# Quarter-array keys and scores in the first attention, with loads, folds and exponentials in another order

## The chip, the cores and the metric

The kernel runs on the 8 NeuronCores of one Trainium2 chip. Each core has its own engines: PE (TensorE, matrix products), DVE (VectorE), ACT (ScalarE), POOL (GpSimd) and SP, whose queue issues most loads. All cores run the same program on different sequences and exchange nothing. The metric is the device time of the slowest core in microseconds (us); three runs of the kernel before gave 127.28 us as the median (126.8 to 127.89).

## The reference

The input x is 32 sequences of 64 tokens and 256 channels; a context of the same length has 64 channels. Two layers follow one another, each an attention over the context and a feed-forward block:

```
x = x + tanh(g_xattn[0]) * attn0(layernorm(x), ctx, ctx)    # RMS norm, RoPE, 16 query heads of 16, 4 key heads, causal softmax
x = x + tanh(g_ffn[0])   * moe(layernorm(x))                # router over 8 experts, top 2, gelu(gate) * up, down
x = x + tanh(g_xattn[1]) * attn1(layernorm(x), ctx)         # latent attention: products of several weight matrices
x = x + tanh(g_ffn[1])   * ffn(layernorm(x))                # weights rounded to fp8, silu(gate) * up, down
```

In attn0 head h of the queries meets key head h // 4, so the 4 query heads of a group share one key head of 16 channels. In the experts every token goes through all 8 experts and the results are weighted by the router's combination (0 for those not chosen).

## The kernel before

Each core holds 4 sequences, 256 tokens, as two tiles t of 128 tokens (two sequences b each). There is no loop on the chip: the program is a fixed list of instructions for each engine, written out by hand in the engine's own block, and semaphores tie the lists together. The order of the calls in a block is the order of work; an engine that waits holds up everything behind it in its list. All loads go through SP's list, which waits too: a load of experts 4 to 7 waits until its place in the ring of 4 buffers is free (the gate and up part for `s_gu`, the down part for `s_dn`).

**First attention.** POOL makes the roped keys `k_roped`, ACT repeats them (`repeat_keys`, L788, 4 instructions, one half of the rows zeroed by a 0/1 scale so that a 128-row product has two sequences' keys side by side), DVE makes `pair_rstd` (L522), PE's `keysT` (L1001) multiplies the two, 4 products for each t, and `keys` (L797) on ACT, or L539 on DVE for half of tile 1, writes the 4 masked copies into `k_blockdiag`. `queriesT` (L1007) transposes the queries; `queries0` (L804) writes them into a block-diagonal tile that POOL zeroed at the start (L403). `scores(t, j)` (L1013 the causal mask in bf16, L1015 two fp32 products with 256 columns) fills one bank of 8 heads. DVE then takes `maximum` (L544) and `shift` (L549), ACT the exponential (L809), PE transposes the probabilities (`probsT_`, L1024), ACT and DVE copy them (L813, L554), PE multiplies by the values (`heads_`, L1033), `headsT_`, `project0`, and DVE adds the result and normalises. An fp32 product is two MATMUL records in the trace, a bf16 one is one. `keep_busy` (L1114) are products of zeros that nobody reads; the numbers in `WARM` say how many stand at each place.

**Folds.** The weights of the second attention are multiplied with each other ahead of it, in 12 folds: `fold_a1` (0, 1), `fold_a2` (2, 3), `fold_m` (4 to 7), `fold_out` (8 to 11). They are pieces of PE work that depend on weights alone; each is read out by ACT (L830) and, from 4 on, by DVE (L572), and they stand in PE's list between other work. `FOLD_AT = {1: 4, 3: 5, 5: 6}` puts folds 4, 5 and 6 behind the gate and up products of experts 2, 4 and 6; fold 7 stands behind the last expert.

**Experts.** For each expert, `up(e)` on PE (L1170, 24 products) needs the weights split in a high part (ACT, L836, `weights_high`) and a low part (POOL, L433, `low`), `gelu` (ACT, L876), `product_e` (DVE, L648), `down(e)` (L1181, 4 fp32 products with 256 columns), `mix` (DVE, L655). Between them DVE and ACT round the last block's weights to fp8 in nine pieces (L577, L582, L587; L883, L888). On ACT, `weights_high(e + 4)` stands ahead of the overflow step that DVE's `fp8` waits for and ahead of the next `gelu`.

**Second attention.** `queries` (L1207), `scores1` (L1216), `maximum1`, `shift1`, `exps1` (L924), `normalise`, `probsT_1` (L1223), `context` (L1228), `project1` (L1235); then the fp8 block (L1281, L1287).

## Time and profile before

| what | value |
|---|---|
| median of 3 runs | 127.28 us (126.8 to 127.89) |
| the profiled execution | 126.78 us, of it 124.4 us between the first and the last instruction of the slowest core (core 2) |
| PE busy | 115.3 us (93%), 866 instructions |
| DVE, ACT, POOL busy | 91.0 (73%), 64.0 (51%), 44.5 (36%) us |
| loads | 19.54 MB, mean 157 GB/s |

```profile
PE   5989998999899999999979999999998999999980
DVE  0679894457575927991599999977489988885861
ACT  4066654532579329521655362774579687014730
PEclk9999999999999999999999999999999999999999
DMA  4999999999999992979398910000000000000002
```

These are lines of part 2 of the page: the span in 40 slices of 3.1 us, each digit the busy share in tenths; PEclk is the clock that PE was granted, 9 for full speed. The first attention fills slices 2 to 11, the experts 11 to 25, the second attention 26 to 35, the last block the rest. PE is at 9 nearly everywhere, DVE and ACT have holes, and the DMA engines are busy for the first half and then alternate.

In the timelines that follow, a row is: start, busy time, engine, line, operation, what is written and read, the shape, the number of records merged in the row, and in brackets the idle time ahead of it with what ended it. Records on PE overlap a little, so the distance of two rows' starts is the better price of the first.

### The profile page before, as it was taken

How to read it: one execution, taken by the hardware profiler on the slowest of the kernel's cores; microseconds unless marked ns; L12 is line 12 of the kernel's file. 1: busy time of each engine (PE TensorE's matmuls, PEld its weight loads, DVE VectorE, ACT ScalarE, POOL GpSimd, SP SyncE). 2: the span in 40 equal slices, each digit the busy share in tenths (PEclk: the TensorE clock that was granted, in tenths of full speed). 3: DMA queues.
4: the chain of work that ended last, by engine and by line, in shares of the span. 5: the costliest groups of instructions: out<-in, count | busy, mean ns of one | idle time of the engine just before them, and what ended most of it. 6: DMA issues, size and time to landing. Idle time of an engine off the chain costs nothing.

```text
span 124.4 us, 2327 instructions; the slowest of 8 cores (122.2 to 124.4 us)
## 1 busy us (share of the span) xinstructions
PE 115.3 (93%) x866; PEld 96.0 (77%) x868; DVE 91.0 (73%) x233; ACT 64.0 (51%) x123; POOL 44.5 (36%) x49
## 2 busy tenths in 40 slices
PE   5989998999899999999979999999998999999980
PEld 2355787886799999999959997879983659749970
DVE  0679894457575927991599999977489988885861
ACT  4066654532579329521655362774579687014730
POOL 5547300080525999940789800000038200000001
PEclk9999999999999999999999999999999999999999
DMA  4999999999999992979398910000000000000002
GB/s 77 187 323 302 284 331 334 342 312 334 314 323 343 315 270 95 189 217 292 117 246 250 302 79 0 0 8 0 0 0 0 5 0 0 0 0 0 5 0 84
DMA packets 5050, 19.54 MB, mean 157 GB/s; under 512 B 560, under 2 KB 1328, under 8 KB 4400
## 3 DMA queue, kind: packets, MB, share of 16 engines
q1 hardware_dynamic: 4896, 19.27, 52.4%
q8 instruction: 7, 0.11, 0.4%
q10 hardware_dynamic: 144, 0.13, 0.3%
q14 instruction: 3, 0.02, 0.1%
HBM read 19.13 MB, written 0.26 MB: 156 GB/s over the span
## 4 chain that ended last, share of the span: by engine, by line
PE 39%; issue 25%; DVE 17%; DMA 12%; ACT 2%; SPq 1%; POOL 1%; POOLq 1%; DVEq 0%; ACTq 0%
DMA expert_raw<-in_experts 7%; PE bank L1170 7%; DMA early_inputs<-in_early 5%; PE bank L1207 5%; DVE x_res L655 3%; PE bank L1033 3%; PE bank L1015 3%; PE bank L1181 3%; PE bank L1069 2%; DVE k_repeated L582 2%; PE bank L1067 2%; PE bank L1047 2%; PE bank L1024 2%; PE bank L1001 2%; DVE k_repeated L577 2%
## 5 line engine op out<-in xcount | busy, mean ns | idle before, releaser
L433 POOL TENSOR_TENSOR expert_lo<-expert_raw,expert_hi 128x512 fp32r<-128x512 f32 x16 | 23.8, 1511 | 26.5 <-ACT expert_hi L836 17.9
L1181 PE MATMUL bank<-expert_raw,layer_weights 128*128 128x256 f32 x64 | 15.4, 384 | 1.2 <-issue 1.2
L1170 PE MATMUL bank<-yT_hi,expert_hi 128*128 128x256 f32 x64 | 14.1, 302 | 0.0
L1181 PEld LDWEIGHTS bank<-expert_raw,layer_weights 128*128 128x128 f32 x64 | 11.6, 190 | 3.0 <-issue 1.7
L836 ACT ACTIVATE expert_hi<-expert_raw 128x1024 fp32r<-128x1024 f32 x8 | 8.4, 1052 | 9.4 <-DMA expert_raw<-in_experts 9.4
L1170 PE MATMUL bank<-yT_hi,expert_lo 128*128 128x256 f32 x64 | 12.8, 281 | 0.0
L1170 PE MATMUL bank<-yT_lo,expert_hi 128*128 128x256 f32 x64 | 12.7, 280 | 0.0
L1114 PE MATMUL bank<-zeros_bf 128*128 128x512 bf16 x39 | 11.3, 442 | 1.4 <-POOL zeros_bf L401 1.3
L1170 PEld LDWEIGHTS bank<-yT_hi,expert_hi 128*128 128x128 f32 x64 | 10.2, 189 | 0.3
L587 DVE SCALAR_TENSOR_TENSOR ffn_w<-q_blockdiag 128x512 fp32r<-128x512 f32 x5 | 4.7, 930 | 7.1 <-ACT q_blockdiag L888 7.0
L1170 PEld LDWEIGHTS bank<-yT_lo,expert_hi 128*128 128x128 f32 x64 | 9.8, 188 | 0.0
L1170 PEld LDWEIGHTS bank<-yT_hi,expert_lo 128*128 128x128 f32 x64 | 9.8, 188 | 0.0
L336 POOL TENSOR_TENSOR probs<-probs,score_max 128x512 f32<-128x512 f32 x2 | 2.1, 1042 | 21.1 <-ACT probs L944 21.1
L1114 PEld LDWEIGHTS bank<-zeros_bf 128*128 128x128 bf16 x40 | 4.3, 111 | 6.5 <-issue 2.7
L465 POOL TENSOR_TENSOR y<-y,x_res 128x256 f32<-128x256 f32 x1 | 0.7, 723 | 23.9 <-DVE y L770 23.9
L648 DVE TENSOR_TENSOR layer_weights<-q_cos_sin,bank 128x256 f32<-128x256 f32 x16 | 6.5, 410 | 1.5 <-ACT q_cos_sin L876 1.5
L1091 PEld LDWEIGHTS bank<-a1T_a,layer_weights 128*128 128x128 f32 x64 | 7.6, 192 | 0.1
L1091 PE MATMUL bank<-a1T_a,layer_weights 128*128 128x64 f32 x64 | 7.6, 271 | 0.0
L655 DVE SCALAR_TENSOR_TENSOR x_res<-bank,comb,x_res 128x256 f32<-128x256 f32 x16 | 7.0, 472 | 0.1
L1235 PE MATMUL bank<-layer_folded 128*128 128x256 f32 x48 | 6.3, 291 | 0.0
L1235 PEld LDWEIGHTS bank<-layer_folded 128*128 128x128 f32 x48 | 5.9, 192 | 0.5 <-issue 0.5
L876 ACT ACTIVATE q_cos_sin<-bank 128x256 f32<-128x256 f32 x16 | 5.3, 372 | 1.0 <-PE bank L1170 1.0
(172 smaller groups left out, 263.1 us busy)
## 6 DMA issues: line engine op xcount, KB each, us to landing
expert_raw<-in_experts SPq DMA_DIRECT2D x8, 512.0 KB, 12.7
layer_weights<-in_layer SPq DMA_DIRECT2D x2, 1536.0 KB, 14.1
layer_weights<-in_layer SPq DMA_DIRECT2D x1, 2560.0 KB, 13.6
ffn_raw<-in_ffn SPq DMA_DIRECT2D x3, 768.0 KB, 18.9
layer_weights<-in_layer SPq DMA_DIRECT2D x2, 1024.0 KB, 18.9
expert_raw<-in_experts SPq DMA_DIRECT2D x8, 256.0 KB, 10.5
next_inputs<-in_next SPq DMA_DIRECT2D x1, 528.0 KB, 13.0
kv_in<-in_kv SPq DMA_DIRECT2D x1, 512.0 KB, 24.0
```

Source lines behind the costliest of these rows:

```text
L433: G.tensor_tensor(wlo[:, e % RING, cols], raw[:, e % RING, cols], whi[:, e % RING, cols].bitcast(FP32), ALU.subtract).then_inc(s_wl, 1)
L587: V.scalar_tensor_tensor(ffn_piece(ffw, n), f8c[n % 2], 0.0, f8t[n % 2], ALU.mult, ALU.add).then_inc(s_q8, 1)
L648: V.tensor_tensor(act_[:, e % 2, f], gl[:, f], ps_u[e % 2][f], ALU.mult).then_inc(s_ac, 1)
L655: V.scalar_tensor_tensor(x[:, t], ps_d[e][t], comb[:, t, e:e + 1], x[:, t], ALU.mult, ALU.add).then_inc(s_mix, 1)
L836: A.activation(whi[:, e % RING], raw[:, e % RING, EPARTS[0]], ACT.Copy).then_inc(s_wh, 1)
L876: A.activation(gl[:, f], ps_g[e % 2][f], ACT.Gelu).then_inc(s_gl, 1)
L1091: last = mm(ps_fold[i][:, n * DCTX:(n + 1) * DCTX], wq[:, h, c * P:(c + 1) * P], a2[:, h // 2, (h % 2) * DCTX:(h % 2 + 1) * DCTX], start=T ...
L1114: mm(bank[bank_i][:], zeros[:, 0:P], zeros[:], start=True, stop=True)
L1170: last = mm(dst, ww[:, c, o:o + P], yy[:, c], start=(j + c == 0), stop=(j == 2 and c == CT - 1))
L1181: last = mm(ps_d[e][t], act_[:, e % 2, f, t * P:(t + 1) * P], w[:, f], start=(f == 0), stop=(f == 1))
L1207: last = mm(ps_qt[i][:, (q % 2) * TOK:(q % 2 + 1) * TOK], w[:, c, q * P:(q + 1) * P], yy[:, c], start=(j + c == 0), stop=(j == 2 and c == ...
L1235: last = mm(ps_y1[t], cc[:, t, q], w[:, q], start=(j + q == 0), stop=(j == 2 and q == NP - 1))
```

## The change

- **Keys.** The repeated keys are written once, without zeroed halves (`repeat_keys`, one ACT instruction instead of four). `keysT` makes 16 products of 64 rows by 64 columns instead of 8 of 128 by 128, in an order that goes round the four quarters of the array (rows of sequence b, columns of either side).
- **Key copies.** All eight are ACT's; DVE's two (L539) are gone. The first of tile 1's stands ahead of `queries0(0)`.
- **Queries.** `queries0` is one copy of 128 x 512 instead of two of 64 rows, POOL's zeroing (L403) is gone.
- **Scores.** `scores(t)` makes a whole tile at once: 4 mask products and 8 key products in the quarters, in place of 2 and 4 on the full array. Row halves write different banks.
- **Rope tables.** The two products that make `cos_sin_qw` are DVE's instead of POOL's.
- **Padding.** `WARM` is 18, 8, 2, 2, 5, 13, 2 (with the fourth used twice) where it was 18, 4, 3, 13, 2: 12 more zero products, all in the first attention.
- **Order.** `heads_(0)` stands behind `probsT_(1)` and DVE's `shift(1, 1)` ahead of both probability copies; two products of fold 3 move behind `up(0)`; fold 6 leaves the expert loop and stands behind `down(7)`, fold 7 is cut in two around the transpose of tile 1; fold 8 stands behind `scores1`; in ACT's list `exps1(0, 0)` passes `queries(3)` and the folds and `spread_(8)` move.
- **Loads.** The last four experts' parts and `ffn(2)` are issued in another order.

```diff
-WARM = 18, 4, 3, 13, 2
+WARM = 18, 8, 2, 2, 5, 13, 2
...
+    keys4 = krep[:].rearrange("p t g b n d -> p (t g b n d)")[:, 0:NT * KVH * GQ * HD].rearrange("p (t g n) -> p t g n", t=NT, g=KVH)
+    kblock = kbd[:].rearrange("p t g n k -> p t (g n k)").rearrange("p t (x i n k) -> p t x i n k", x=2, i=2, n=GQ)
...
-    ps_k = [bank[6 + t][:, 0:KVH * S].rearrange("p (g n) -> p g n", g=KVH) for t in range(NT)]
+    ps_k = [banks[:, 6:8, t * 2 * S:(t + 1) * 2 * S].rearrange("p x (i n) -> p x i n", i=2) for t in range(NT)]
...
-    FOLD_AT = {1: 4, 3: 5, 5: 6}
+    FOLD_AT = {1: 4, 3: 5}
...
-            expert(4)
-            expert(5)
+            expert(4, (0,))
             ffn(2)
-            expert(6)
-            expert(7)
+            expert(5, (0,))
+            expert(4, (1,))
+            expert(6, (0,))
+            expert(5, (1,))
+            expert(7, (0,))
+            expert(6, (1,))
+            expert(7, (1,))
...
-            G.memset(qbd[:], 0.0).then_inc(s_q0, 1)
...
-            def keysT(t):
-                pe.wait_ge(s_krep, 2 * (t + 1))
-                pe.wait_ge(s_ep, t + 1)
-                for g in range(KVH):
-                    last = mm(ps_k[t][:, g], krep[:, t, g].rearrange("p b n d -> p (b n d)"), epair[:, t], start=True, stop=True)
+            def keysT():
+                pe.wait_ge(s_krep, 1)
+                for t in range(NT):
+                    pe.wait_ge(s_ep, t + 1)
+                    for i in range(2):
+                        for g, b, side in ((2 * i, 0, 0), (2 * i, 1, 1), (2 * i + 1, 0, 1), (2 * i + 1, 1, 0)):
+                            rows, to = slice(64 * b, 64 * b + 64), slice(64 * side, 64 * side + 64)
+                            last = mm(ps_k[t][to, b, i], keys4[rows, t, g], epair[rows, t], start=True, stop=True)
                 last.then_inc(s_kT, 1)
...
-            def scores(t, j):
-                pe.wait_ge(s_qbd, 2 * (t + 1))
-                pe.wait_ge(s_kba, GQ + t * GQ // 2)
-                mm(ps_s[t][j], mask[:, 0:P], mask[:, P:P + 512], start=True, stop=False, skip_group_check=True)
-                for g in (2 * j, 2 * j + 1):
-                    last = mm(ps_s[t][j][:, (g % 2) * 256:(g % 2 + 1) * 256], qbd[:, t, g],
-                              kbd[:, t, g].rearrange("p n k -> p (n k)"), start=False, stop=True, skip_group_check=True)
+            def scores(t):
+                pe.wait_ge(s_qbd, t + 1)
+                pe.wait_ge(s_kba, GQ * (t + 1))
+                tiles = ((0, 0), (1, 1), (0, 1), (1, 0))
+                for r, b in tiles:
+                    rows, to = slice(64 * r, 64 * r + 64), slice(64 * b, 64 * b + 64)
+                    mm(ps_s[t][r][to], mask[rows, 64 * r:64 * r + 64], mask[rows, P:P + 512], start=True, stop=False, skip_group_check=True)
+                for i in range(2):
+                    for r, b in tiles:
+                        rows, to = slice(64 * r, 64 * r + 64), slice(64 * b, 64 * b + 64)
+                        last = mm(ps_s[t][r][to, i * 256:(i + 1) * 256], qbd[rows, t, 2 * i + (r ^ b), to],
+                                  kblock[rows, t, b, i].rearrange("p n k -> p (n k)"), start=False, stop=True, skip_group_check=True)
                 last.then_inc(s_sc, 1)
...
```

PE's list in the first attention, from `keysT` to the first `heads_`. Before:

```order
L1001 MATMUL bank<-pair_rstd,k_repeated 128x64 x8
L1114 MATMUL bank<-zeros_bf 128x512 x4
L1007 MATMUL bank<-early_inputs,probs 128x128 x4
L1114 MATMUL bank<-zeros_bf 128x512 x3
L1013 MATMUL bank<-identity_mask_bf 128x512
L1015 MATMUL bank<-k_blockdiag,q_blockdiag 128x256 x2
...
L1024 MATMUL bank<-early_inputs,probs 128x128 x8
L1067 MATMUL bank<-layer_weights 128x128
L1069 MATMUL bank<-layer_weights 64x128 x2
L1033 MATMUL bank<-next_inputs,probsT 64x34 x16
L1024 MATMUL bank<-early_inputs,probs 128x128 x8
```

The same place now:

```order
L1008 MATMUL banks<-pair_rstd,k_repeated 64x64 x16
L1131 MATMUL banks<-zeros_bf 128x512 x8
L1014 MATMUL banks<-early_inputs,probs 128x128 x4
L1131 MATMUL banks<-zeros_bf 128x512 x2
L1025 MATMUL banks<-identity_mask_bf 64x512 x4
L1029 MATMUL banks<-k_blockdiag,q_blockdiag 64x256 x8
...
L1131 MATMUL banks<-zeros_bf 128x512 x5
L1038 MATMUL banks<-early_inputs,probs 128x128 x8
...
L1131 MATMUL banks<-zeros_bf 128x512 x2
L1038 MATMUL banks<-early_inputs,probs 128x128 x8
L1049 MATMUL banks<-next_inputs,probsT 64x34 x16
```

Products are twice as many and half as tall and wide, zero products stand at four places instead of two, and the second tile's transposes come ahead of the first tile's `heads_`.

PE's list behind the last expert (`down` of experts 6 and 7 is the first row), with the transposes of the normalised x (L1108). Before:

```order
L1181 MATMUL bank<-expert_raw,layer_weights 128x256 x8
L1091 MATMUL bank<-a1T_a,layer_weights 128x64 x8
L1108 MATMUL bank<-early_inputs,y 128x128 x4
L1101 MATMUL bank<-layer_weights 64x256 x4
L1207 MATMUL bank<-yT_hi,layer_folded 128x256 x4
```

And now:

```order
L1197 MATMUL banks<-expert_raw,layer_weights 128x256 x8
L1107 MATMUL banks<-a1T_a,layer_weights 128x64 x8
L1125 MATMUL banks<-early_inputs,y 128x128 x2
L1107 MATMUL banks<-a1T_a,layer_weights 128x64 x5
L1125 MATMUL banks<-early_inputs,y 128x128 x2
L1107 MATMUL banks<-a1T_a,layer_weights 128x64 x3
L1224 MATMUL banks<-yT_hi,layer_folded 128x256 x4
```

Two folds of eight products fill the place where one fold of eight and `fold_out(8)` (L1101) stood.

ACT's list in the second attention, from the third copy of the queries to the second copy of the probabilities. Before:

```order
L888 ACTIVATE k_repeated<-k_repeated 128x512
L919 ACTIVATE k_blockdiag<-bank 128x512
L883 ACTIVATE q_blockdiag<-ffn_raw 128x512
L924 ACTIVATE probs<-probs,rstd_layer 128x512
L944 ACTIVATE probs<-bank 128x512 x2
L924 ACTIVATE probs<-probs,rstd_layer 128x512 x2
L830 ACTIVATE layer_folded<-bank 128x512 x2
L924 ACTIVATE probs<-probs,rstd_layer 128x512
L928 ACTIVATE probsT<-bank 128x512
L830 ACTIVATE layer_folded<-bank 128x512
L928 ACTIVATE probsT<-bank 128x512
```

And now:

```order
L889 ACTIVATE k_repeated<-k_repeated 128x512
L925 ACTIVATE probs<-probs,rstd_layer 128x512
L920 ACTIVATE k_blockdiag<-banks 128x512
L945 ACTIVATE probs<-banks 128x512 x2
L925 ACTIVATE probs<-probs,rstd_layer 128x512 x2
L831 ACTIVATE layer_folded<-banks 128x512
L925 ACTIVATE probs<-probs,rstd_layer 128x512
L831 ACTIVATE layer_folded<-banks 128x512 x2
L929 ACTIVATE probsT<-banks 128x512
L831 ACTIVATE layer_folded<-banks 128x512
L929 ACTIVATE probsT<-banks 128x512
```

Folds 9 and 10 stand behind the last exponential instead of ahead of it, and fold 8 has come in ahead of it.

## Rows read from the trace of the kernel before

**Rows 1.** The spans and granted clocks of the cores.

```profile
core 2: 124.4 us, clock 1.000
core 7: 124.3 us, clock 1.000
```

**Rows 2.** Timeline of PE, core 2, the first attention (columns as told above).

```profile
7.94 2.00 PE L1001 MATMUL bank<-pair_rstd,k_repeated 128*128 128x64 f32 x16 [0.50 <-DMA early_inputs<-in_early]
...
12.32 0.38 PE L1013 MATMUL bank<-identity_mask_bf 128*128 128x512 bf16 x1 [0.27 <-issue]
12.54 1.02 PE L1015 MATMUL bank<-k_blockdiag,q_blockdiag 128*128 128x256 f32 x4
...
17.91 1.09 PE L1024 MATMUL bank<-early_inputs,probs 128*128 128x128 f32 x8
...
19.98 1.82 PE L1033 MATMUL bank<-next_inputs,probsT 128*64 128x34 f32 x32 [0.39 <-DVE probsT L554]
...
26.59 0.38 PE L1067 MATMUL bank<-layer_weights 128*128 128x128 f32 x2
...
28.92 0.49 PE L1067 MATMUL bank<-layer_weights 128*128 128x128 f32 x2
...
32.73 0.60 PE L1108 MATMUL bank<-early_inputs,y 128*128 128x128 f32 x4
```

**Rows 3.** Timeline of DVE, core 2, the first attention.

```profile
8.64 0.84 DVE L526 SCALAR_TENSOR_TENSOR q_cos_sin<-x_res,mean_var,cos_sin_qw 128x256 f32<-128x256 f32 x1 [0.76 <-POOL cos_sin_qw L416]
...
13.60 0.69 DVE L544 TENSOR_REDUCE score_max<-bank 128x8 f32<-128x512 f32 x1 [0.19 <-PE bank L1015]
...
17.77 0.68 DVE L544 TENSOR_REDUCE score_max<-bank 128x8 f32<-128x512 f32 x1
```

**Rows 4.** Timeline of ACT, core 2, the first attention.

```profile
9.08 1.57 ACT L797 ACTIVATE k_blockdiag<-bank,early_inputs 128x256 f32<-128x256 f32 x4 [0.87 <-PE bank L1001]
...
19.04 0.60 ACT L813 ACTIVATE probsT<-bank 128x512 f32<-128x512 f32 x1 [0.42 <-PE bank L1024]
```

**Rows 5.** Timeline of PE, core 2, later: column-halved products.

```profile
81.48 1.08 PE L1101 MATMUL bank<-layer_weights 128*64 128x256 f32 x8
...
86.95 1.09 PE L1216 MATMUL bank<-kv_blockdiag,k_blockdiag 128*64 128x128 f32 x16
```

**Rows 6.** Timelines of SP, ACT and DVE, core 2, around expert 6's load.

```profile
50.06 10.40 SPq L367 DMA_DIRECT2D expert_raw<-in_experts  x4
...
58.75 1.06 ACT L836 ACTIVATE expert_hi<-expert_raw 128x1024 fp32r<-128x1024 f32 x1 [4.88 <-DMA expert_raw<-in_experts]
...
60.36 1.36 DVE L587 SCALAR_TENSOR_TENSOR ffn_w<-q_blockdiag 128x512 fp32r<-128x512 f32 x1 [3.81 <-ACT q_blockdiag L888]
```

**Rows 7.** Timeline of PE, core 2, the experts.

```profile
63.87 1.97 PE L1181 MATMUL bank<-expert_raw,layer_weights 128*128 128x256 f32 x8 [0.92 <-issue]
68.51 1.89 PE L1091 MATMUL bank<-a1T_a,layer_weights 128*128 128x64 f32 x16
70.24 1.95 PE L1181 MATMUL bank<-expert_raw,layer_weights 128*128 128x256 f32 x8
...
77.00 1.97 PE L1181 MATMUL bank<-expert_raw,layer_weights 128*128 128x256 f32 x8 [0.24 <-issue]
```

**Rows 8.** Timelines of ACT and PE, core 2, the second attention.

```profile
95.54 0.72 ACT L924 ACTIVATE probs<-probs,rstd_layer 128x512 f32<-128x512 f32 x1
...
97.21 0.60 ACT L928 ACTIVATE probsT<-bank 128x512 f32<-128x512 f32 x1
...
97.86 0.70 PE L1228 MATMUL bank<-probsT,kv_blockdiag 128*128 128x512 f32 x1
```

**Rows 9.** Timelines of DVE and PE on core 7, its start and its last experts.

```profile
7.68 0.63 DVE L123 SCALAR_TENSOR_TENSOR rsqrt_steps<-rsqrt_steps 128x2 f32<-128x2 f32 x1
...
9.54 1.97 PE L1001 MATMUL bank<-pair_rstd,k_repeated 128*128 128x64 f32 x16 [2.06 <-DVE pair_rstd L522]
...
74.94 3.89 PE L1181 MATMUL bank<-expert_raw,layer_weights 128*128 128x256 f32 x16
```

134 lines of the change are left out of this document (67 added, 67 removed).

## The prediction

> **What bounds the kernel now.** I read the cores first: core 2 and core 7 end within 0.1 us of each other, both at a granted clock of 1.000 [rows 1], so both must gain, or nothing does. Then the timeline of PE. From the first `heads_` at 19.98 [rows 2] to the end of the experts PE's rows follow one another; the only holes in core 2's expert stretch are 0.92 us and 0.24 us ahead of two `down` products [rows 7]. So there the list of PE's work is the time, and what counts is what is taken out of that list. Ahead of 19.98 it is a chain through all engines: the keys' product starts at 7.94, when the early inputs land; ACT copies keys from 9.08 [rows 4]; scores start at 12.32 [rows 2]; DVE takes the first maximum at 13.60 and the fourth at 17.77 [rows 3]. Behind the experts PE mostly waits for normalisations and exponentials.
>
> The loads are late once: expert 6's gate and up part is issued at 50.06 and ACT starts on it at 58.75 after 4.88 us of idling; the overflow step behind it in ACT's list is late, and DVE idles 3.81 us until 60.36 [rows 6]. DVE's arrears then make the holes in PE.
>
> **The first attention, step by step (core 2).** No row shows four products at once, only two in the column halves: 8 with 128 columns take about 1.02 (busy 1.09), 4 with 256 columns about 1.02 (1.08) [rows 5]. One fp32 product of 256 columns on the full array is 0.43 (L1015: 4 records, 0.86 to 1.02 [rows 2]). So two halves cost 0.255 a product, 0.59 of one after another. Bounds for a quarter product: 0.43/4 = 0.11 below, 0.43 above. I apply the 0.59 a second time, for the row halves: 0.35, or 0.15 for a product of 256 columns. A mask product, 0.22 by the starts of L1013 and L1015 [rows 2], becomes 0.08. `scores(t)` is then 8 x 0.15 + 4 x 0.08 = 1.5 us, against 2 x (0.22 + 0.86) = 2.2 now. A key product has few columns and costs its weights: the nearest row is L1033, 16 products with 64 columns of weights in 1.82, 0.114 each [rows 2]; times 0.59 is 0.067, and 16 make 1.1 us, against 1.9 now. Bounds 0.5 and 1.8.
>
> Now the chain. Keys 7.94 to 9.0. Eight paddings at 0.22: PE is free at 10.8, `queriesT(0)` costs 0.6 as the four transposes of L1108 do [rows 2], 11.4. DVE makes the rope tables itself, two products of 256 elements at up to 0.47 from 7.9 on; it has been idle then, waiting for POOL, and starts L526 at 8.64 [rows 3], so this is free, covered by that wait. ACT: five key copies at 1.57/4 = 0.39 [rows 4] from 9.1 give 11.1; one copy of 512 elements, 0.60 [rows 4], 12.0. Scores 12.05 to 13.55, first maximum at 13.6: **exactly where it is now**. The one ACT repeat of the keys ends before the inputs land and costs nothing.
>
> DVE: a maximum and a shift take (17.77 - 13.60)/3, about 1.35 without the wait in it [rows 3]. Four pairs end at 19.0, the exponential (0.72 [rows 8]) at 19.8. PE: ACT's three other key copies, `queriesT(1)` 13.55 to 14.15, `queries0(1)` 14.8, `scores(1)` to 16.35, five paddings 17.45, `probsT_(0)` 1.05 (L1024 [rows 2]) 18.5, two pieces of fold 0 at 0.6 (0.38 of L1067 and two halves like L1216's 0.13) 19.7, two paddings 20.15, `probsT_(1)` 21.2. `heads_(0)` starts at 21.2 instead of 19.98. From there to the transposes of y PE's list takes 12.75 now (19.98 to 32.73 [rows 2]); `probsT_(1)` (1.05) and two products of fold 3 (0.5, half of L1015's row) are out of it: 11.2, so 32.4, **0.3 earlier**. The 0.5 comes back behind `up(0)`: 0.2 later at `up(1)`. The twelve added paddings, 2.6 us of PE, are what eats the gain of the scores; without them the chain would be bound by the exponentials.
>
> **The experts.** Fold 6 leaves: 1.73 us (68.51 to 70.24 [rows 7]). Loads: `ffn(2)` and expert 6's part no longer stand behind `down(1)`'s wait. The part is issued near 45 instead of 50.06, with the same 8.7 us of transfer it lands near 54, where ACT comes to it. DVE's 3.81 us hole goes and with it its arrears, so PE's 0.92 and 0.24 go: 1.16 on core 2. `ffn(2)` now stands ahead of expert 5's part; ACT's next work there waits for DVE in any case, so up to 3 us are covered. Core 7 has only 3.89 - 2 x 1.8 = 0.3 to win here [rows 9]. Sum at the end of `down(7)`: 0.2 - 1.73 - 1.16 = -2.7 (core 7: -1.8).
>
> Behind `down(7)` PE has fold 6 (1.73), five products of fold 7 (1.1), three more (0.65) and transposes (0.45), 3.9 us, where 3.8 with waits stood: 0.1 to 0.2 back. `fold_out(8)`, 1.0, goes to the place behind `scores1`.
>
> **The second attention.** The exponential of the last part starts at 95.54 and takes 0.72 [rows 8]. Now ACT has folds 9, 10, 11 and two probability copies behind it, five at 0.5 to 0.6: 98.8, when `context` can start; today it starts at 97.86 [rows 8]. That is 0.8 lost (0 if PE's waits ahead take it, 1.0 at most, the whole fold). The earlier `exps1(0, 0)` wins nothing: DVE's next maximum waits for scores. It delays `queries(3)` by half a microsecond, inside that 0.8.
>
> **Sum.** Core 2: -2.7 + 0.2 + 0.8 = -1.7. Core 7 starts its keys late, at 9.54, since POOL's rope products slowed DVE's short steps (0.63 where 0.16 is usual); with them gone its keys start some 0.8 earlier [rows 9]: -0.8 - 1.8 + 1.0 = -1.6. The profiled run's 126.78 gives 125.1. It lies 0.5 under the median of 127.28, which gives 125.6. I forecast **125.3 us**.
>
> **Weighed against the Trainium skill.** First the rows: two halves cost 0.59, not 0.50 [rows 5]. "TensorEngine Tiling (Array Packing)", Tiling Modes, says that tiles load weights and multiply in parallel; four quarters would then cost a quarter, and the sum would be that of the second case below. On the other side the rows show L1067 at 0.49 after column-halved products and 0.38 after full ones [rows 2]. The same section says that a change of the tiling mode drains the engine, which would be the third case.
>
> **The cases.**
> - *As worked out*: 125.3, own range 124.4 to 126.2, chance 0.42.
> - *Fuller overlap*: keys 0.5, scores 1.1. Scores would start 0.4 and end 0.8 earlier, `heads_(0)` starts at 20.0, 1.2 earlier: 124.1. For it: small products have most to hide. Against it: 0.59. Chance 0.16.
> - *A drain at each change of shape*: 0.49 - 0.38 = 0.11 at six changes, five of them on the path: 0.55 more, 125.8. Chance 0.10.
> - *The load still comes late*: the queue moves no more than it does now, expert 6 lands past 57, PE keeps its 1.16: 126.4. Chance 0.10.
> - *Quarters overlap in columns only*: `scores` 8 x 0.255 + 4 x 0.13 = 2.6, keys 1.8. First maximum at 15.4, `scores(1)` ends at 19.2, `heads_(0)` at 24.0: 2.8 more, 128.1. Chance 0.10.
> - *Slower: the quarters run one after another.* `scores` is 8 x 0.43 + 4 x 0.22 = 4.3 us, twice on PE's way. First maximum at 17.1, `scores(1)` done at 22.7, `heads_(0)` at 27.5 instead of 21.2: 131.6. It decides as soon as `scores(t)` takes over some 2.8 us. Against it: the column halves do overlap. Chance 0.07.
> - *Nothing gained*: the paddings and the second attention's 0.8 eat it all, 127.3. For it: 2.6 us of padding, core 7's small holes. Chance 0.05.
>
> **How the numbers follow.** A measurement of this kernel tells 1% from no change; that is 126.0 and 128.6. Faster: 0.38 of the first case, the second, 0.08 of the third: 0.62. Slower: the sixth and 0.03 of the fifth: 0.10. Within 1%: 0.28. The range, 123.8 to 127.4, leaves out the fifth and the sixth case and a little at the low end, some 0.19.
>
> **What would show it.** Key products 1.1 us from first to last start, `scores` 1.5, the first maximum 5.7 us behind the start of the keys; `heads_(0)` near 21; PE without holes from there to `down(7)`; ACT's work on expert 6 before 55; no eight fold products between experts 6 and 5; `context` 0.8 later, counted from `queries`. The forecast is wrong if `scores` exceeds 2 us, if a core that started late keeps its delay, or if the granted clock falls below 1.000 where PE now waits.

## The result

The changed kernel takes 125.59 us in the median of 4 runs (125.33 to 125.76); the kernel before, run beside it, 127.38 (126.8 to 127.89). The ratio is 0.986, with a 95% interval of 0.981 to 0.991: faster, by 1 to 2%. A later series of 6 runs on another occasion gave 0.982 (0.979 to 0.986). The profiled execution took 125.72 us, of it 123.6 us on the slowest core, which is now core 7; core 2 takes 123.1. Before, these two cores took 124.3 and 124.4 [rows 1].

All rows in this part are from the changed kernel, its columns those of the timelines before. First the spans:

```profile
core 1: 122.2 us, clock 1.000
core 2: 123.1 us, clock 1.000
core 7: 123.6 us, clock 1.000
```

PE on core 7, from the keys to the first `heads_` (L1131 are the paddings, L1008 the keys, L1014 the transposed queries, L1025 and L1029 mask and scores, L1038 the transposed probabilities, L1049 `heads_`):

```profile
8.40 0.69 PE L1008 MATMUL banks<-pair_rstd,k_repeated 64*64 64x64 f32 x32 [1.36 <-DMA early_inputs<-in_early]
9.03 1.90 PE L1131 MATMUL banks<-zeros_bf 128*128 128x512 bf16 x8
...
12.18 0.41 PE L1025 MATMUL banks<-identity_mask_bf 64*64 64x512 bf16 x4 [0.30 <-issue]
12.39 1.06 PE L1029 MATMUL banks<-k_blockdiag,q_blockdiag 64*64 64x256 f32 x16
13.38 0.66 PE L1014 MATMUL banks<-early_inputs,probs 128*128 128x128 f32 x4
...
19.47 0.60 PE L1131 MATMUL banks<-zeros_bf 128*128 128x512 bf16 x2
19.91 1.04 PE L1038 MATMUL banks<-early_inputs,probs 128*128 128x128 f32 x8
20.88 1.67 PE L1049 MATMUL banks<-next_inputs,probsT 128*64 128x34 f32 x29
```

By the starts, the keys take 9.03 - 8.40 = 0.63 us (1.9 before) and `scores(0)` 13.38 - 12.18 = 1.20 (2.2 before). Both replace rows of [rows 2]. The same core's experts 4 and 5, ACT, DVE and PE:

```profile
47.72 1.06 ACT L837 ACTIVATE expert_hi<-expert_raw 128x1024 fp32r<-128x1024 f32 x1 [5.75 <-DMA expert_raw<-in_experts]
49.33 1.43 DVE L593 SCALAR_TENSOR_TENSOR ffn_w<-q_blockdiag 128x512 fp32r<-128x512 f32 x1 [4.40 <-ACT q_blockdiag L889]
52.00 1.06 ACT L837 ACTIVATE expert_hi<-expert_raw 128x1024 fp32r<-128x1024 f32 x1 [0.52 <-DMA expert_raw<-in_experts]
52.89 1.97 PE L1197 MATMUL banks<-expert_raw,layer_weights 128*128 128x256 f32 x8 [0.95 <-issue]
```

Expert 6's part (ACT starts on it at 55.72) is waited for no longer; on core 2 of the kernel before that wait was the 4.88 us of [rows 6]. But now ACT waits 5.75 us for expert 4's part, its overflow step stands behind that wait, DVE idles 4.40, and PE has a new hole of 0.95 us ahead of `down(2)`. Before, ACT could start on expert 4 at 46.28 on this core.

**The sections of PE's list.** The rest of the analysis measures five distances between starts in PE's timeline: K, the first key product; H, the first `heads_`; Y, the first transpose of y for the experts; Q, the first `queries` product; F, the first product of the last block. From H on, a section without a wait for a load has the same length on every core and in every kernel that does not change it, within 0.05 us; so the smallest value is read as the length of the list (the floor, in what follows), and what stands over it, the excess, is a wait. The floor still holds short waits that every core has. K to H, in which DVE's chain counts too, varies a little more.

| section | before, 8 cores | changed, 8 cores | changed, later run |
|---|---|---|---|
| K (start of keys) | 7.48 to 9.54 | 7.97 to 8.61 | 7.62 to 8.46 |
| K to H | 11.69 to 12.04 | 12.41 to 12.80 | 12.40 to 12.43 |
| H to Y | 12.75 | 11.07 | 11.07 |
| Y to Q | 47.97 to 49.77 | 47.33 to 48.81 | 47.31 to 48.24 |
| Q to F | 29.62 | 30.36 | 30.36 |
| F to PE's end | 8.79 | 8.78 | 8.78 |

The floor of Y to Q falls by only 0.64 (47.97 to 47.33), though a fold of 1.73 us has left it. Two products of fold 3 have come into it (0.44), the first router product waits longer for ACT's copy of the transposed y (0.61 on core 3 against 0.35 on core 5 of the kernel before), and behind `down(7)` the list is 3.97 us (75.44 to 79.41, core 3) where it was 3.56 (76.68 to 80.24, core 5 before).

Read for core 2: K to Y 24.79 before and 23.80 now, Y to Q 49.77 and 48.62, Q to F 29.62 and 30.36; that is -1.0, -1.15 and +0.75, and the span falls by 1.3. For core 7: K 1.14 earlier, K to Y -0.9, Y to Q +0.1 (the fold is gone and the new hole has come), Q to F +0.75; with a final store that ends 0.45 later after PE than before, the span falls by 0.7. What delays that last store is not shown.

### The profile page after: what moved, and what is told of

The parts are those of the page before. It is cut to its first block, busy times and chain, and to the rows that moved or that the text cites. A ratio compares the mean times of both kernels' runs of the same rounds, so it can differ in the third digit from the quotient of the medians.

```text
span 123.6 us, 2412 instructions; the slowest of 8 cores (122.1 to 123.6 us)
## 1 busy us (share of the span) xinstructions
PE 113.6 (92%) x916; PEld 93.6 (76%) x916; DVE 90.4 (73%) x233; ACT 63.3 (51%) x120; POOL 41.3 (33%) x46
## 4 chain that ended last, share of the span: by engine, by line
PE 63%; issue 21%; DMA 5%; DVE 4%; ACT 1%; POOL 1%; SPq 1%; POOLq 1%; DVEq 0%
PE banks L1186 18%; PE banks L1197 11%; PE banks L1107 6%; DMA early_inputs<-in_early 5%; PE banks L1224 5%; PE banks L1131 3%; PE banks L1049 3%; PE banks L1085 2%; PE banks L1083 2%; PE banks L1063 2%; PE banks L1233 2%; PE banks L1095 2%; DVE score_max L706 2%; PE banks L1038 1%; DVE prob_sum L712 1%
## 5 line engine op out<-in xcount | busy, mean ns | idle before, releaser
L1197 PE MATMUL banks<-expert_raw,layer_weights 128*128 128x256 f32 x64 | 15.1, 382 | 0.9 <-issue 0.9
L1131 PE MATMUL banks<-zeros_bf 128*128 128x512 bf16 x52 | 14.2, 418 | 1.3 <-POOL zeros_bf L412 1.3
L1186 PE MATMUL banks<-yT_hi,expert_hi 128*128 128x256 f32 x64 | 14.1, 302 | 0.0
L1197 PEld LDWEIGHTS banks<-expert_raw,layer_weights 128*128 128x128 f32 x64 | 11.6, 190 | 2.4 <-issue 1.1
L1186 PE MATMUL banks<-yT_hi,expert_lo 128*128 128x256 f32 x64 | 12.8, 281 | 0.0
L1186 PE MATMUL banks<-yT_lo,expert_hi 128*128 128x256 f32 x64 | 12.7, 280 | 0.0
L1131 PEld LDWEIGHTS banks<-zeros_bf 128*128 128x128 bf16 x52 | 5.2, 105 | 7.5 <-issue 2.8
L1186 PEld LDWEIGHTS banks<-yT_hi,expert_hi 128*128 128x128 f32 x64 | 10.2, 189 | 0.3
L1186 PEld LDWEIGHTS banks<-yT_lo,expert_hi 128*128 128x128 f32 x64 | 9.8, 188 | 0.0
L1186 PEld LDWEIGHTS banks<-yT_hi,expert_lo 128*128 128x128 f32 x64 | 9.8, 188 | 0.0
L1107 PE MATMUL banks<-a1T_a,layer_weights 128*128 128x64 f32 x64 | 7.7, 271 | 0.0
```

The costliest lines, as they stand in the source:

```text
L1107: last = mm(ps_fold[i][:, n * DCTX:(n + 1) * DCTX], wq[:, h, c * P:(c + 1) * P], a2[:, h // 2, (h % 2) * DCTX:(h % 2 + 1) * DCTX], start=T ...
L1131: mm(bank[bank_i], zeros[:, 0:P], zeros[:], start=True, stop=True)
L1186: last = mm(dst, ww[:, c, o:o + P], yy[:, c], start=(j + c == 0), stop=(j == 2 and c == CT - 1))
L1197: last = mm(ps_d[e][t], act_[:, e % 2, f, t * P:(t + 1) * P], w[:, f], start=(f == 0), stop=(f == 1))
```

## The experiments

All start from the changed kernel. Ratios are against the kernel before, run on the same chip beside each; that kernel's median was 126.76 to 126.92 in these series, so the ratio and not the time is to be compared with the first result. The expectations give times that count from 125.6; they are read as differences to the changed kernel. It was run again (the first row) beside the last three kernels only, so the others are compared with it by their ratios; the difference of two ratios is known to some 0.6 us. Three kernels that only change how the quarters are used ran once each and have no row: 125.97 us (one quarter after another), 124.70 (neighbouring quarters) and 130.62 (a quarter repeated).

| kernel | median us | ratio, interval | K to H | Y to Q | Q to F |
|---|---|---|---|---|---|
| changed, later | 124.49 | 0.982 (0.979 to 0.986) | 12.40 to 12.43 | 47.31 to 48.24 | 30.36 |
| `ffn(2)` later | 124.22 | 0.981 (0.977 to 0.985) | 12.42 | 47.32 to 47.34 | 30.36 |
| old loads | 126.17 | 0.996 (0.993 to 0.998) | 12.40 to 12.66 | 47.40 to 49.99 | 30.36 |
| no paddings | 126.09 | 0.993 (0.989 to 0.997) | 11.84 to 15.51 | 47.32 to 47.75 | 30.36 |
| old folds | 125.01 | 0.987 (0.983 to 0.991) | 12.40 to 12.48 | 48.70 to 48.83 | 29.61 |
| second order | 124.50 | 0.982 (0.979 to 0.986) | 12.40 to 12.48 | 47.32 to 48.56 | 30.58 |
| rope on POOL | 124.72 | 0.984 (0.980 to 0.988) | 12.40 to 12.88 | 47.33 to 47.70 | 30.36 |
| context first | 124.15 | 0.980 (0.977 to 0.984) | 12.41 to 12.58 | 47.32 to 47.82 | 30.33 |
| moved pads | 124.19 | 0.979 (0.976 to 0.983) | 11.84 to 12.54 | 47.33 to 48.62 | 30.34 |

### The loads

> Only `ffn(2)` moves, from ahead of expert 5's gate and up part to behind it. Theory (the transfer issued right behind expert 4's part takes part of its rate): ACT starts on expert 4 about 1.0 us earlier on every core (core 7: 46.7 instead of 47.72), the hole ahead of down(2) (0.95 on core 7, 1.26 on core 5) goes, and the time falls by 0.7 to 1.0 us against the changed kernel's 125.6, to 124.7. Rival 1 (expert 4's part is late for want of a later issue or of other traffic such as ffn(1)): the start stays at 47.7 and nothing moves. Rival 2 (the delay only passes on): expert 4 is earlier, but expert 5's or expert 6's part lands later and a hole of the same size stands ahead of another down product; time 125.6.

```diff
             expert(4, (0,))
-            ffn(2)
             expert(5, (0,))
+            ffn(2)
             expert(4, (1,))
```

ACT starts on expert 4 at 45.67 on core 7 and the hole is gone from all eight cores. That alone would confirm the theory, so it needed a control.

> The changed kernel unaltered, run beside the three below. The traces so far give the same floor in every kernel with its parts (keys to heads_ 12.41 us, heads_ to transposes 11.07, transposes to queries 47.32, queries to context 16.11); what varies is the hole ahead of down(2) (0 to 1.5 us). Theory (the hole is a race between two loads and comes and goes with the run): the floors repeat, some cores show the hole and some do not, time 124.8 to 125.6. Rival (the hole is fixed by the program): it stands on the same cores (0, 2, 5, 6, 7) with the same lengths.

Unaltered, the changed kernel here has it on cores 5 and 2 alone (Y to Q 0.92 and 0.37 over the floor). Core 5, ACT and PE:

```profile
46.90 1.06 ACT L837 ACTIVATE expert_hi<-expert_raw 128x1024 fp32r<-128x1024 f32 x1 [5.48 <-DMA expert_raw<-in_experts]
52.07 1.97 PE L1197 MATMUL banks<-expert_raw,layer_weights 128*128 128x256 f32 x8 [0.68 <-issue]
```

The hole is no fixed property of the program: by the excess of Y to Q it was on six cores in the first trace (0.77 to 1.49 us on cores 0, 2, 5, 6 and 7, 0.34 on core 4), on two here. The theory of the race holds. What decides is when the load lands against PE's own position. In these two traces the excess of Y to Q over 47.32 is ACT's start on expert 4 less Y less 14.6 us: 15.77 and 1.18 on core 7 of the first trace (47.72 - 31.95), 15.51 and 0.92 here on core 5, 13.85 and nothing on core 7 here. The start itself has a mean over the cores of 46.3 before, 47.3 in the first trace of the changed kernel, 45.8 here and 45.3 with `ffn(2)` later. Seven more traces of kernels below that keep this order of loads have means of 45.2 to 45.9 (no paddings 45.3, old folds 45.6, second order 45.9, rope tables 45.7, the three kernels on the quarters 45.2 to 45.8), and the two later ones with `ffn(2)` moved 45.4 and 45.7. So no effect of the move on the landing is shown, and the ratios 0.981 and 0.982 don't tell the two orders apart. Nor does the move remove the hole: in the moved-pads kernel, in which `ffn(2)` stands later too, core 7 shows one again. Core 7 of that kernel, ACT and PE:

```profile
46.76 1.06 ACT L837 ACTIVATE expert_hi<-expert_raw 128x1024 fp32r<-128x1024 f32 x1 [5.57 <-DMA expert_raw<-in_experts]
51.94 1.97 PE L1196 MATMUL banks<-expert_raw,layer_weights 128*128 128x256 f32 x8 [1.06 <-issue]
```

Y is early on that core (30.86), so the rule gives 46.76 - 30.86 - 14.6 = 1.30, and Y to Q is 1.30 over the floor. What is won ahead of the experts is lost again there if the load lands no earlier. Why the load landed 1.0 us later in the first trace than in the kernel before stays open; a mean of 47.3 was not seen again in any trace with this order.

> The list of loads is the one of the kernel before; all else is the changed kernel. Theory: expert 4's part lands 1.0 us earlier again, but expert 6's part is issued near 50 and ACT starts on it only near 57 to 58, DVE gets the hole of nearly 4 us back and PE holes of about 1.2 us on core 2 and 0.3 on core 7; the gain of the new order is then 1.2 - 0.9 = 0.3 us, time 125.9. Rival (PE reaches down(5) 1.7 us earlier with fold 6 gone, so the late load costs more than it did before): holes of 2.5 to 3 us, time 127.5. Rival (the late load is harmless): 124.7.

```diff
-            expert(4, (0,))
-            ffn(2)
-            expert(5, (0,))
-            expert(4, (1,))
...
+            expert(4)
+            expert(5)
+            ffn(2)
+            expert(6)
+            expert(7)
```

0.996 against 0.982: the new order of loads is worth some 1.4% of 126.8, or 1.7 us (give or take 0.6), the largest part of the whole gain as long as the folds stand as they do now. Core 4, ACT and PE:

```profile
58.23 1.06 ACT L833 ACTIVATE expert_hi<-expert_raw 128x1024 fp32r<-128x1024 f32 x1 [3.78 <-DMA expert_raw<-in_experts]
...
63.35 1.97 PE L1193 MATMUL banks<-expert_raw,layer_weights 128*128 128x256 f32 x8 [0.77 <-issue]
68.62 1.97 PE L1193 MATMUL banks<-expert_raw,layer_weights 128*128 128x256 f32 x8 [0.47 <-issue]
75.88 1.97 PE L1193 MATMUL banks<-expert_raw,layer_weights 128*128 128x256 f32 x8 [0.73 <-issue]
```

Expert 6's part is late as in [rows 6], and with fold 6 gone the `down` products reach the late data earlier: three holes with 1.97 us in all, and Y to Q at 49.99, 2.67 over the floor (the holes of [rows 7], on core 2 of the kernel before, were 1.16). As differences to the changed kernel: I expected +0.3 from the holes of the kernel before, the rival had +1.9 from a late load that costs more with fold 6 gone, and +1.7 was measured. The rival holds in the size. Its reason, that a fold that leaves PE's list takes the cover from the load, fits the three holes; a kernel with the old loads and the old folds beside it, which would show it by itself, was not run.

### The quarters of the array

> Same products, other order. Key products: those of one quarter of the array directly behind one another. scores(0): mask and products of one quarter together, then the next quarter. scores(1): two row halves of the same columns alternate, first for one column half, then for the other. Theory (different quarters overlap, the same quarter does not): keys 2.0 to 2.3 us instead of 0.63, scores(0) 4.3 us instead of 1.2, scores(1) 2.3 us (row halves share the work as well as column halves did). Rival (the short time comes from the smaller products alone): keys 0.6, both scores 1.2. Rival (only column halves overlap): scores(1) 4.3.

```diff
-                tiles = ((0, 0), (1, 1), (0, 1), (1, 0))
+                for group in ((((0, 0),), ((0, 1),), ((1, 0),), ((1, 1),)), (((0, 0), (1, 0)), ((0, 1), (1, 1))))[t]:
+                    for r, b in group: masked(r, b)
+                    for i in range(2):
+                        for r, b in group: last = product(r, b, i)
```

(the keys likewise, one quarter after another). None of the three came out. Keys took 1.45 us (8.40 to 9.85), `scores(0)` 1.90, `scores(1)` 1.46. PE, core 7, L1023 the masks and L1027 the products:

```profile
12.92 0.37 PE L1023 MATMUL banks<-identity_mask_bf 64*64 64x512 bf16 x1 [0.30 <-issue]
13.13 0.37 PE L1027 MATMUL banks<-k_blockdiag,q_blockdiag 64*64 64x256 f32 x1
13.14 0.40 PE L1023 MATMUL banks<-identity_mask_bf 64*64 64x512 bf16 x1
...
13.63 0.40 PE L1023 MATMUL banks<-identity_mask_bf 64*64 64x512 bf16 x1
13.78 1.12 PE L1027 MATMUL banks<-k_blockdiag,q_blockdiag 64*64 64x256 f32 x10
14.82 0.66 PE L1013 MATMUL banks<-early_inputs,probs 128*128 128x128 f32 x4
```

In the list the second mask stands behind the first quarter's mask and four product records. It starts 0.22 us behind the first mask, at a time when only one of those four records has started. So by the starts in the trace PE did not finish one quarter before it began the next, though the list has them in that order. The four masks (the third at 13.38) start 0.22 to 0.25 us apart, and each quarter then needs 0.22 + 4 x 0.215 = 1.08: 3 x 0.24 + 1.08 = 1.8 of the 1.90.

> Same products, other order. Key products: two row halves of the same columns alternate. scores(0): two column halves of the same rows alternate, first for one row half, then for the other. scores(1): all four quarters in turn, but each shares its rows or its columns with the one before, instead of the diagonal order. Theory: keys 1.1 to 1.3 us, scores(0) 2.3 to 2.6 us, scores(1) 1.2 us as with the diagonal order. Rival (a product waits for the one before if they share rows or columns): scores(1) 2.3 us. Rival (any two different quarters give the full overlap): keys 0.6, scores(0) 1.2.

Keys 0.91 us (8.22 to 9.13), `scores(0)` with column halves in turn 1.45 (12.20 to 13.65), `scores(1)` with all quarters in turn but no diagonal 1.21 (14.99 to 16.20). That last is the theory: which neighbours follow one another does not matter. The first two are shorter than it said, again because the second group starts before the first has ended. Row halves (1.46 above) and column halves (1.45) cost the same. By K to H the two kernels lose 1.65 and 0.5 us to the changed one.

> Ahead of each scores(t) the mask and the two products of one quarter of the array are computed three times more, into the same place (the output is the same). Theory (each quarter works off its own products one after another, at 0.22 us a mask and 0.43 a product as the full array does, and beside the other quarters): four sets of 1.08 us in that quarter, so scores(t) takes 1.2 + 3 x 1.08 = 4.4 us. Rival (products of a quarter size are simply short, about 0.12 us each, wherever they stand): 1.2 + 9 x 0.12 = 2.3 us.

```diff
+                for _ in range(3):
+                    mm(ps_s[t][0][0:64], mask[0:64, 0:64], mask[0:64, P:P + 512], start=True, stop=False, skip_group_check=True)
+                    for i in range(2): mm(ps_s[t][0][0:64, i * 256:(i + 1) * 256], qbd[0:64, t, 2 * i, 0:64], ...)
                 for r, b in tiles:
```

In PE's timeline of core 7 L1024 and L1026 are the added masks and products, L1030 the masks of `scores` itself:

```profile
11.98 0.37 PE L1024 MATMUL banks<-identity_mask_bf 64*64 64x512 bf16 x1 [0.30 <-issue]
14.14 0.38 PE L1024 MATMUL banks<-identity_mask_bf 64*64 64x512 bf16 x1
14.57 0.41 PE L1030 MATMUL banks<-identity_mask_bf 64*64 64x512 bf16 x3
15.22 0.38 PE L1030 MATMUL banks<-identity_mask_bf 64*64 64x512 bf16 x1
16.39 0.66 PE L1014 MATMUL banks<-early_inputs,probs 128*128 128x128 f32 x4
```

Each repeated set takes 1.08 us ((14.14 - 11.98)/2), and `scores(0)` 16.39 - 11.98 = 4.41 where 4.4 was expected: a product of 64 rows by 64 columns takes 0.43 us in its quarter, as long as the full array needs for 128 by 128 (0.43, [rows 2]). The four quarters at once are the whole gain; the smaller shape is none. The 14.57 row shows the other thing again: the other three quarters' masks start while three records ahead of them in the list (two product records of the third set, and the mask at 15.22, all of the busy quarter) have not.

### The paddings

> The 19 paddings between the keys' products and `heads_` (8, 2, 2, 5 and 2) are taken out; the 18 ahead of the keys and the ones late in the program stay. Theory (the paddings stand on the path: probsT_(1) starts right when one ends, and the granted clock does not depend on them within 12 us): PE waits for ACT instead; scores(0) 0.3 to 0.5 us earlier, `heads_(0)` 0.5 to 0.8 us earlier, time 125.0. Rival 1 (ACT and DVE set the pace, paddings only fill waits): the time stays within 0.2 us of 125.6. Rival 2 (the granted clock falls where PE now waits): products of PE take longer somewhere between 9 and 30 us, time 126 to 128.

```diff
-WARM = 18, 8, 2, 2, 5, 13, 2
+WARM = 18, 0, 0, 0, 0, 13, 2
```

Both effects are there, on different cores. Core 3's clock stayed at 1.00 up to 28 us, and there K to H is 11.84, 0.57 us less than with paddings. On the seven others the clock fell; on cores 1 and 2 K to H is 15.51 and 15.04, on the other five 13.45 to 13.73. The spans and mean clocks of three cores:

```profile
core 1: 124.1 us, clock 0.957
core 2: 124.5 us, clock 0.955
core 3: 121.6 us, clock 0.993
```

Core 1 in stretches of 2 us (columns: stretch, its length, busy time and records of PE, PEld, DVE, ACT and POOL, then PE's granted clock, the DMA share and GB/s):

```profile
8.00:10.00 2.00, 0.16 (x12) 0.02 (x3) 1.49 (x5) 1.77 (x5) 0.13 (x1) 1.00 0.96 307
10.00:12.00 2.00, 0.86 (x8) 0.65 (x12) 1.97 (x7) 1.06 (x4) 1.75 (x4) 0.75 0.94 301
12.00:14.00 2.00, 2.00 (x20) 0.83 (x15) 0.27 (x3) 0.79 (x3) 1.31 (x3) 0.50 1.05 302
18.00:20.00 2.00, 2.00 (x13) 1.85 (x10) 1.67 (x3) 0.25 (x1) 0.00 (x0) 0.50 0.92 332
```

After 2 us with 0.16 us of PE work the clock falls to 0.50, the lower of its two levels (1.2 GHz), and is still there from 18 to 20 us; in that time 16 product records (L1029, at 12.19) take 1.95 us instead of 1.06. Without paddings the kernel is at 0.993 against 0.982: 1.4 us slower (give or take 0.7) where 0.6 faster was expected. The rival on the clock holds, and the theory with it where the clock does not fall.

> The kernel above, and the paddings of the first attention thinned: 5 instead of 8 ahead of queriesT(0), 3 instead of 2 behind it, none instead of 2 between the fold and probsT_(1); 15 instead of 19. Theory (paddings cost what they delay, and are needed only so that no stretch of PE is left thin): keys to heads_ 11.9 us instead of 12.41, granted clock 1.00 throughout, time 0.5 below the kernel above. Rival (the clock falls as without paddings): 1.5 us and more above it on the cores where it falls.

The clock held (1.00 in every 4 us from 8 to 32 on all eight cores), so four paddings less did it no harm in this trace. K to H is 11.84 on core 5, but up to 12.54 on the cores whose keys start early: there PE waits up to 0.71 us (core 3) for DVE's queries, and the earlier K is not passed on. H itself came 0.1 us earlier in the mean of the cores than in the kernel it was made from, and the ratios (0.979 and 0.980) are the same. The gain expected did not come; on the early cores the paddings had stood in the shadow of DVE's chain. On core 7 the keys start at 7.47 and the hole shown above takes 1.30 us back.

### The folds and the second attention

> The later folds stand as before: fold 6 between experts 6 and 5, fold 8 ahead of the queries, folds 9 to 11 alone in the second attention, on PE, ACT and DVE; `exps1(0, 0)` behind `queries(3)`. The rest is the changed kernel. Theory (the step of the prediction: -1.73 in the experts, +0.1 to 0.2 behind down(7), +0.75 in the second attention): down(7) ends 1.7 us later, queries to context 0.75 shorter, sum +0.8, time 126.4. Rival 1 (the moves only shift work from a full place to another full place): 125.6. Rival 2 (ACT in the second attention is not what binds): queries to context stays 16.1, time 127.3.

```diff
-    FOLD_AT = {1: 4, 3: 5}
+    FOLD_AT = {1: 4, 3: 5, 5: 6}
...
-            fold_m(6)
+            fold_m(7)
             transpose_y(1, 0)
-            fold_m(7, range(5))
             transpose_y(1, 1)
-            fold_m(7, range(5, 8))
+            fold_out(8)
```

The move of the folds is worth 48.70 - 47.32 = 1.38 us in the experts and costs 30.36 - 29.61 = 0.75 behind the queries: 0.63 us, and the ratios, 0.987 and 0.982, say 0.6 too, though their intervals overlap; the sections are what shows it. The theory held, at a little less than its 0.8. It does not say why the second attention loses 0.75. The prediction had a reason, ACT's list; the next kernel tries it.

> Only the order in the second attention: on PE probsT_1(0,0) stands behind fold_out(9) instead of behind fold_out(10), fold_out(11) behind probsT_1(0,1); on ACT the copies of the probabilities stand ahead of the folds of the same time (fold 8, exponential, copy, fold 9, copy, copy, fold 10, copy, fold 11). Theory (ACT's folds 9, 10 and 11 ahead of the two copies cost the 0.75 us): `context` starts 0.7 to 1.0 us earlier, time 124.8. Rival 1 (the exponential of the last part and the normalisation bind, not ACT's copies): context starts at most 0.2 earlier, 125.5. Rival 2 (the folds' low parts, now later on DVE, hold back DVE's work on the context): context earlier, projections later by the same, 125.6.

```diff
-            fold(9)
-            fold(10)
             probsT_(0, 0)
-            fold(11)
+            fold(9)
             probsT_(0, 1)
             probsT_(1, 0)
-            spread_(8)
+            fold(10)
             probsT_(1, 1)
+            fold(11)
+            spread_(8)
```

(this is ACT's part). Q to `context` stayed at 16.11 us, the first projection came 0.54 later (20.32 behind the queries instead of 19.78), and Q to F rose to 30.58. None of the three expectations had that. In the changed kernel the last thing `context` waits for is ACT's copy, in this one PE's own list. Core 7 of the changed kernel, PE:

```profile
96.56 1.12 PE L1245 MATMUL banks<-probsT,kv_blockdiag 128*128 128x512 f32 x2 [0.59 <-ACT probsT L929]
```

Core 7 of the reordered kernel, PE (L1118 fold 11, L1240 transposed probabilities, L1245 `context`) and ACT:

```profile
93.22 1.08 PE L1118 MATMUL banks<-layer_weights 128*64 128x256 f32 x8
93.32 0.60 ACT L929 ACTIVATE probsT<-banks 128x512 f32<-128x512 f32 x1
94.23 0.66 PE L1240 MATMUL banks<-early_inputs,probs 128*128 128x128 f32 x4
94.72 1.02 PE L1245 MATMUL banks<-probsT,kv_blockdiag 128*128 128x512 f32 x2
```

ACT's copy ends at 93.92, 0.8 us ahead of `context`, with the wait gone; but PE has fold 11 and a transpose to do first.

> `ffn(2)` behind expert 5's part, and a new order in the second attention: probsT_1(0,0) behind fold_out(9); both contexts of tile 0 behind fold_out(11), ahead of the transposes of tile 1; tile 1's contexts behind the first projection of tile 0; ACT's copies of probabilities ahead of folds 9 to 11, the context copies of tile 0 ahead of the copies of tile 1, `spread_(8)` between the score copies; DVE's excess(8) and rounded(8) between the two context_low. Theory (PE's own list, 16 products of fold_out(11) and the second tile's transposes included, binds the context as much as ACT does, so both must be reordered): queries to context 15.6 us instead of 16.1, context to the first projection 2.1 instead of 3.7, end of PE's work 2.0 to 2.7 us earlier counted from the queries; no hole ahead of down(2); time 122.0. Rival (the context is early but the projections wait for the folds' low parts on DVE and project1 ends as before): first projection early, last one not, time 124.3, that of the load fix alone.

```diff
-            probsT_1(1, 0)
+            fold_out(11)
             context(0, 0)
-            probsT_1(1, 1)
             context(0, 1)
+            probsT_1(1, 0)
+            probsT_1(1, 1)
+            project1(0, 0)
             context(1, 0)
             context(1, 1)
```

Here `context` starts 15.61 behind the queries, as worked out, and the first projection 18.37 instead of 19.78. And Q to F is 30.33 against 30.36. Core 1:

```profile
94.81 1.98 PE L1245 MATMUL banks<-probsT,kv_blockdiag 128*128 128x512 f32 x4
...
97.58 1.19 PE L1252 MATMUL banks<-layer_folded 128*128 128x256 f32 x8
98.61 1.88 PE L1245 MATMUL banks<-expert_raw,kv_blockdiag 128*128 128x512 f32 x4
99.92 5.35 PE L1252 MATMUL banks<-layer_folded 128*128 128x256 f32 x40
```

The projections end at 105.27, 26.1 us behind the queries (79.19); in the changed kernel on core 7 they end at 106.53, again 26.1 behind 80.45. What PE has to do between the queries and the end of the projections fills the time nearly whole in either order: PE's waits of 0.15 us and more in this section are 0.18 for the scores and 0.59 for `context` in the changed kernel, 0.18 and 0.41 for a transpose in this one. In the kernel before they are 0.23, 0.50 and 0.18 (core 2), all ahead of transposes of the probabilities. So `fold_out(8)` brought 1.0 us of products into a section with some 0.9 us of waits, and only about 0.25 us of it was hidden; the 0.75 that is left is PE's own list. That no order could hide more is not shown: 0.6 to 0.8 us of waits are left in every order tried. I expected 3.6 us below the changed kernel and measured 0.3. The rival, that the projections would end as before, holds in what it says of them, though its reason, DVE's parts of the folds, does not show: no row of the projections has a wait.

### The rope tables

> The two products of the rope table of the queries go back from DVE to POOL; all else is the changed kernel. Theory (POOL's products beside DVE's short steps delay the pair scales and the keys on the cores where the inputs come late): keys start near 9.5 on core 7 and 6 again, up to 1.1 us later, at 8.4 to 8.6 on the others as now; time 126.2. Rival (the keys start when the inputs land, which varies by core and run): start of the keys as in the changed kernel, 7.97 to 8.61, time 125.6.

The keys start at 9.03, 8.86 and 8.85 on cores 0, 3 and 6, at 7.49 to 8.27 on the others. The late starts came, though smaller (up to 0.4 us later than any core of the changed kernel, where 1.1 was expected) and only partly on the cores named: core 7 starts at 7.49. In the twelve traces of kernels with the tables on DVE, none of the 96 cores starts later than 8.61. On core 0:

```profile
7.47 1.23 POOL L424 TENSOR_TENSOR cos_sin_qw<-early_inputs 128x256 f32<-128x256 f32 x2 [0.72 <-DMA early_inputs<-in_early]
7.50 0.62 DVE L119 TENSOR_TENSOR rsqrt_steps<-variances,rstd 128x2 f32<-128x2 f32 x1
8.16 0.56 DVE L121 TENSOR_TENSOR rsqrt_steps<-rsqrt_steps,rstd 128x2 f32<-128x2 f32 x1
9.03 0.69 PE L1009 MATMUL banks<-pair_rstd,k_repeated 64*64 64x64 f32 x32 [2.04 <-DVE pair_rstd L529]
```

DVE steps of 0.16 us become 0.62 and 0.56 while POOL works on the table; a core that gets them in the middle of its chain starts the keys late, as core 7 did in [rows 9]. In time the kernel is at 0.984, not told apart from 0.982, where 0.6 us were expected: in the trace the late cores (0, 3, 6) had no hole in the experts, Y to Q being 47.33 and 47.34 there.

## Why the prediction came out as it did

The time (125.3 forecast, 125.59 measured) and the side were right, and that is in part luck: the steps on the quarters and on the experts' section were off in opposite directions, by 0.6 to 0.7 us and by 1.0 to 1.5 us on the two cores, and the reason given for the second attention was wrong.

- **Four quarters at 0.35 of serial: too dear.** The terms were 1.1 us for the keys and 1.5 for `scores(t)`; 0.63 and 1.20 were measured, near the case of fuller overlap (0.5 and 1.1). I had applied the 0.59 of two column halves twice. The repeated quarter shows another law: each quarter works through its own products at full-array speed, and what is left, 0.12 us of 1.20, includes the start of the others. By this the 0.59 was no factor at all but a start of some 0.16 us on top of two products one after another (1.02 - 2 x 0.43, an estimate from [rows 5]). K to H is 12.41 where 13.3 was forecast; on core 2 K to Y was 23.8, forecast 24.5, and 23.5 on cores without a small wait. The Trainium skill says in "TensorEngine Tiling (Array Packing)", Tiling Modes, that different tiles load weights and multiply in parallel; the rows agree (1.20 us for four quarters, 1.08 for one). The two dearer cases of the quarters are out. The drain of the third case is not: the rows allow at most 0.12 us behind a block of scores, and it had put 0.11 on each change.
- **"The twelve added paddings, 2.6 us of PE, are what eats the gain of the scores": only in part.** On the one core where the clock held without any padding, all 19 together cost 0.57 us. Without them the clock fell on seven cores of eight. The forecast had named a falling clock as what would make it wrong, and had not priced what the paddings buy: it had them as pure cost.
- **DVE's tables free, keys of a late core 0.8 earlier: right**, 1.14 on core 7, and the mechanism was seen again with the tables back on POOL.
- **`heads_` to the transposes 11.2: 11.07. Right**, with 0.26 us that comes back as a longer wait of the router's products behind it.
- **Fold 6 out, -1.73, with 0.1 to 0.2 back: the mechanism right, the return too small.** The kernel with the old folds gives 1.38 net, so 0.35 came back; on core 2 itself the list behind `down(7)` had held a wait of 0.20.
- **Loads, -1.16 on core 2, -0.3 on core 7: the step that failed.** Expert 6's part came without a wait (ACT at 55.72 on core 7, forecast before 55) and its holes went. But the step read the effect of the new order on experts 5 and 6 alone; that expert 4's part could be late was not in it. That gave a hole of 0.95 us on core 7 and 1.05 on core 2, and with what the late data costs behind it 1.18 and 1.30 in Y to Q. On another occasion the same program had it on two cores of eight (0.92 and 0.37 in Y to Q). The step was also too small: the old loads beside the new folds cost 1.7 us, not 0.3 to 1.16.
- **Second attention +0.8: the size right (0.75), the reason wrong.** It was put down to ACT's folds ahead of the copies. Two kernels that take them out of the way change Q to F by +0.22 and -0.03. PE's list reaches `context` as late as ACT's copies do, and fold 8 makes it longer; freeing ACT won nothing.
- **Sum.** Core 2: -1.7 forecast, -1.3 in the span; K to Y was 0.7 better than forecast (-1.0 against -0.3), Y to Q 1.0 worse (-1.15 against 0.5 - 1.73 - 1.16 + 0.2 = -2.2). Core 7: -1.6 and -0.7; the keys' start was 0.3 better, K to Y 0.6 better, Y to Q 1.45 worse (+0.12 against 0.5 - 1.73 - 0.3 + 0.2 = -1.33), of it 1.18 the new hole, and the last store 0.45 later. Without the quarters' surplus of some 0.6 us the time would have come out near 126.2 (an estimate), still in the range, but for that reason the 125.3 was met by luck.

No version tried beats the changed kernel beyond what the measurement tells: the best have 0.979, 0.980 and 0.981 against 0.982, with intervals of 0.004 to either side.

## What to carry to other kernels

When the lists of two engines reach the same place at the same time, taking work from one of them buys nothing: add up the whole list of the engine that comes next, here PE's from the queries to the projections, before a stall is put down to the engine that the trace names. A transfer's slack must be read for every load behind a change of the issue order, the first one too, and against the work that covers it, which the same change may have taken away. Its landing differs by 1 to 2 us between cores and between runs of one program, so one trace does not show whether a load is safe, and one trace with a change does not show that the change mended it. Products that use a quarter of the array cost the time of a full product each and pay only if the other quarters have work within reach in the list.

## What the runs showed of the hardware that was not expected

- A product of 64 rows by 64 columns with 256 moving columns takes 0.43 us in fp32, as on the full array. With the masks and two products in each, four quarters together take 1.20 us where one alone takes 1.08.
- By the starts in the trace, PE begins products of an idle quarter ahead of three records of a busy one that stand before them in the list (rows at 13.14 and 14.57 above). So blocks of one quarter each cost 1.90 us and not the 4.3 of four blocks in turn.
- Without the paddings PE's clock fell in the first attention on seven of eight cores (one trace); on core 1 it was at the lower level from 12 to 20 us, and its product rows took 1.95 us instead of 1.06.
- POOL's products on 128 x 256 stretch DVE's short steps beside them from 0.16 to about 0.6 us.
